# Attention and mixture-of-experts block: one pass over a batch cut into four equal stages

## The diff under test

The step for a batch becomes four stages of 11 units. Every unit of a stage has a unit of max scores, one of transposed scores and, at six places, a piece of weighted values: group 3 of batch b with scores of group 0 of b and values of group 3 of b-1, then groups 0, 1 and 2 of batch b+1 with groups 1, 2 and 3 of b. The transposes, q, k, v, projection, router, ranks, both layer norms, routing and the parts are put between single units. The first two of the four query and key blocks (half 0 of the heads) are computed in stage 4 of the step before, their stacks are stored and loaded at the start of the step, and stage 2 waits for them; half 1 is computed in stage 1, loaded behind the maxima's rows in stage 2, and awaited at stage 4. The scatters of a batch move one step later, between masks. A piece of values waits only for the masks of its own units. The experts' weights come in quarters during the last two steps; VectorE makes half of the high parts, and the last two quarters' low parts stand behind the whole routing of the last batch. A PSUM bank's turn is given by one list of uses (mv_order, ma_order). Some waits lose the no-op behind them.

The diff, cut to the order of the work (the comments name the engine):

```diff
 # SyncE
+            def store_parts(n, half):
+                for side in range(2):
+                    sp.wait_ge(low_ready, 4 * n + 2 * half + side + 1)
+                    sp.dma_start(parts_d[n % 2, side, :, half * 8:(half + 1) * 8, :, :].rearrange("s h d t -> (h d) s t"),
+                                 parts[:, 2 * side + half, :, :]).then_inc(half_stored[half], 16)
+            def load_stacks(n, half):
+                wait(sp, st_full, ST_UNITS * (NG * (n - 2) + 2 * half + 2))
+                sp.wait_ge(half_stored[half], 32 * (n + 1))
+                hs = slice(8 * half, 8 * half + 8)
+                for side, stack, order in ((0, q_stack, Q_PARTS), (1, k_stack, K_PARTS)):
+                    for g, part in enumerate(order):
+                        sp.dma_start(stack[DH * g:DH * (g + 1), n % 2, hs, :],
+                                     parts_d[n % 2, side, part, hs].rearrange("h d t -> d h t")).then_inc(half_loaded[n % 2][half], 16)
...
+            def body(b):
+                core, post, nxt, ahead = flags(b)
+                n = b + 1
+                if nxt:
+                    store_parts(n, 0)
+                    load_stacks(n, 0)
+                if b + 3 < B:
+                    sp.wait_ge(mv_full, MV["X1", n] + 1)
+                    load_x(b + 3, n % 2, x_loaded[n % 2])
+                if nxt:
+                    store_parts(n, 1)
+                if core:
+                    wait(sp, ln2_applied, NT * (b - 1))
+                    sp.wait_ge(x1_stored[b % 2], 16 * (b // 2 + 1))
+                    sp.dma_start(x_res[:, b % 2, :, :], x_v[b]).then_inc(res_loaded[b % 2], 16)
+                if b == B - 1:
                     sp.wait_ge(st_full, ST_UNITS * NG * (B - 1))
+                    load_experts(1)
+                if core:
+                    load_maxima(b, 1)
+                if nxt:
+                    load_stacks(n, 1)
+                if post:
+                    sp.wait_ge(mv_done, MV["J1", b - 1] + 1)
+                    sp.dma_start(out_v[b - 1], x_res[:, 1 - b % 2, :, :]).then_inc(x1_stored[1 - b % 2], 16)
+                if b == B - 2:
+                    sp.wait_ge(st_full, ST_UNITS * (NG * b + 2))
                     load_experts(0)
+                if b == B - 1:
+                    for q in (2, 3):
+                        sp.wait_ge(st_full, ST_UNITS * (NG * b + 2 * q - 2))
+                        load_experts(q)
+                if nxt:
+                    load_maxima(n, 0)
...
 # TensorE
+                if piece in (0, 2, 4):
+                    pe.wait_ge(masked, ST_UNITS * at + max(where[hh, j][0] for hh in range(GH)) + 1)
...
-                before = dict(maxima=(s.b, s.par, 2) if core else None, values=(s.b - 1, np_, 3) if post else None)
-                mixed(s, units[:3], **before)
-                if core:
-                    max_transposes(s, s.b, 0)
-                mixed(s, units[3:6], **before)
-                if post:
-                    o_transposes(s, s.b - 1, 2)
-                mixed(s, units[6:], **before)
...
-                between = ((3, o_transposes, (s, s.b - 1, 3)), (5, attn_transposes, (s, 0)), (7, attn_transposes, (s, 1)),
-                           (9, project, (s, 0)), (S_UNITS, project, (s, 1)))
-                u0 = 0
-                for u1, stage, args in between:
-                    if core:
-                        mixed(s, units[u0:u1], maxima=(s.b, s.par, 3), scores=0)
-                    if post:
-                        stage(*args)
-                    u0 = u1
-                if pre:
-                    x_transposes(s, 0)
-                    x_transposes(s, 1)
-                if core:
-                    max_transposes(s, s.b, 1)
-                if pre:
-                    for i in range(4):
-                        qk(s, i)
-                if pre:
-                    v(s, 0)
-                    v(s, 1)
-                if post:
-                    y_transposes(s, 0)
-                    y_transposes(s, 1)
-                for u in units:
-                    if core:
-                        mixed(s, (u,), scores=1, values=(s.b, s.par, 0))
-                    if post and 1 <= u <= NT:
-                        router(s, u - 1)
-                if core:
-                    o_transposes(s, s.b, 0)
-                if post:
-                    ranks(s)
-                if pre:
-                    pe.wait_ge(half_loaded[np_][0], 16 * 12 * (s.half + s.par + 1))
-                mixed(s, units, maxima=(n, np_, 0) if pre else None, scores=2 if core else None,
-                      values=(s.b, s.par, 1) if core else None)
-                if core:
-                    o_transposes(s, s.b, 1)
-                mixed(s, units, maxima=(n, np_, 1) if pre else None, scores=3 if core else None,
-                      values=(s.b, s.par, 2) if core else None)
...
+            def body(b):
+                core, post, nxt, ahead = flags(b)
+                n = b + 1
+                for u in range(S_UNITS):
+                    mixed(u, maxima=(b, 3) if core else None, scores=(b, 0) if core else None,
+                          values=(b - 1, 3) if post else None)
+                    if post and u == 1:
+                        o_transposes(b - 1, 2)
+                    if nxt and u == 3:
+                        qk(n, 2)
+                    if nxt and u == 6:
+                        qk(n, 3)
+                if nxt:
+                    pe.wait_ge(half_loaded[n % 2][0], 16 * 12 * (n // 2 + 1))
+                for u in range(S_UNITS):
+                    mixed(u, maxima=(n, 0) if nxt else None, scores=(b, 1) if core else None,
+                          values=(b, 0) if core else None)
+                    if post and u == 1:
+                        o_transposes(b - 1, 3)
+                    if core and u == 2:
+                        max_transposes(b, 1)
+                    if post and u == 4:
+                        attn_transposes(b - 1, 0)
+                    if post and u == 5:
+                        attn_transposes(b - 1, 1)
+                    if post and u == 7:
+                        project(b - 1, 0)
+                    if post and u == 8:
+                        project(b - 1, 1)
+                    if nxt and u == 9:
+                        v(n, 0)
+                for u in range(S_UNITS):
+                    mixed(u, maxima=(n, 1) if nxt else None, scores=(b, 2) if core else None,
+                          values=(b, 1) if core else None)
+                    if core and u == 1:
+                        o_transposes(b, 0)
+                    if nxt and u == 3:
+                        v(n, 1)
+                    if post and u == 8:
+                        y_transposes(b - 1, 0)
+                    if post and u == 9:
+                        y_transposes(b - 1, 1)
+                    if post and u == 10:
+                        router(b - 1)
+                if nxt:
+                    pe.wait_ge(half_loaded[n % 2][1], 16 * 12 * (n // 2 + 1))
+                for u in range(S_UNITS):
+                    mixed(u, maxima=(n, 2) if nxt else None, scores=(b, 3) if core else None,
+                          values=(b, 2) if core else None)
+                    if ahead and u < KD:
+                        x_transposes(b + 2, u)
+                    if nxt and u == 2:
+                        max_transposes(n, 0)
+                    if core and u == 3:
+                        o_transposes(b, 1)
+                    if ahead and u == 5:
+                        qk(b + 2, 0)
+                    if post and u == 7:
+                        ranks(b - 1)
+                    if ahead and u == 8:
+                        qk(b + 2, 1)
...
 # GpSimd
+            def body(b):
...
+                late = b >= 2
+                if core:
+                    mask_probs(b, 0, (0, 1))
+                if late:
+                    scatter(b - 2, (0, 1))
+                if core:
+                    mask_probs(b, 0, (2, 3))
+                if nxt:
+                    low_part(n, 2)
...
+                if core:
+                    mask_probs(b, 3, (2, 3, 4, 5))
+                if ahead:
+                    low_part(b + 2, 0)
+                if core:
+                    mask_probs(b, 3, (6, 7, 8, 9))
+                if ahead:
+                    low_part(b + 2, 1)
...
 # VectorE
+                for u in range(S_UNITS):
+                    if core:
+                        maxima(b, 3, u)
+                    if u in (0, 2, 4, 5, 8, 9, 10):
+                        go_on(ln1, 1)
+                    if post and u == 1:
+                        normalise(b - 1, 2)
+                    if nxt and u == 3:
+                        qk_rest(n, 2)
+                    if nxt and u == 6:
+                        qk_rest(n, 3)
...
+            for b in range(-1, B + 1):
+                body(b)
+                if b == B:
+                    split_low(2)
```

(223 more changed lines are left out.)

558 lines of the change are left out of this document (221 added, 337 removed).

## The program it belongs to

```python
x = x + attention(layernorm(x))          # causal, scale 16 ** -0.5
x = x + moe(layernorm(x))

def attention(x):                        # x: (8, 512, 256)
    q, k, v = split(x @ c_attn_w + c_attn_b)          # 16 heads of 16
    weights = softmax(where(causal, q @ k.T * scale, -inf))
    return (weights @ v) @ c_proj_w + c_proj_b

def moe(x):                              # tokens: (4096, 256)
    logits = tokens @ router_w.T
    vals, idx = top_k(logits, 2); gates = softmax(vals)
    h = gelu(tokens @ w1[e]); y = h @ w2[e]           # w1: 256x512, w2: 512x256
    return sum over the two chosen experts of gate * y
```

## Where the time went without the edit

| what | value |
|---|---|
| median of 3 runs | 966.69 us |
| the profiled execution's own time | 965.84 us |
| its span in the profile | 964.1 us |
| mean granted TensorE clock (1.00 is full) | 0.89 |
| busy: TensorE | 788.4 us (82%) |
| busy: VectorE | 584.7 us (61%) |
| busy: ScalarE | 421.5 us (44%) |
| busy: GpSimd | 388.5 us (40%) |

### Its profile

The page is one execution under the profiler, slowest core; times in us unless marked ns, Lnnn a source line. Parts: engine busy times, 40 slices in busy tenths (PEclk is TensorE's granted clock), DMA queues, the critical chain, the costliest instruction groups (busy, mean ns, idle before and its releaser), DMA issues.

```text
span 964.1 us, 18620 instructions
## 1 busy us (share of the span) xinstructions
PE 788.4 (82%) x5841; PEld 524.9 (54%) x5842; DVE 584.7 (61%) x1549; ACT 421.5 (44%) x825; POOL 388.5 (40%) x534
## 2 busy tenths in 40 slices
PE   4289688998998998998798796851799999999992
PEld 3135246446446446446346344331688888888882
DVE  4986478588588588588587484248244444444441
ACT  3107434544544544544544443643344444444441
POOL 4704122362362362362362352457144434444342
PEclk9659789699799799799899797865799999999997
DMA  3943912922923923923922925044244334444342
GB/s 109 164 76 95 106 46 89 132 90 91 130 90 97 124 89 98 123 89 100 121 68 93 128 79 187 1 158 159 66 70 81 66 66 77 76 67 74 66 66 28
DMA packets 88933, 90.06 MB, mean 93 GB/s; under 512 B 10753, under 2 KB 84482, under 8 KB 88866
## 3 DMA queue, kind: packets, MB, share of 16 engines
q1 hardware_dynamic: 75362, 71.16, 37.1%
q0 software_dynamic: 13504, 18.03, 10.7%
HBM read 52.78 MB, written 35.99 MB: 92 GB/s over the span
## 4 chain that ended last, share of the span: by engine, by line
PE 65%; DVE 14%; DMA 7%; ACT 4%; issue 4%; SPq 3%; POOL 2%; POOLq 0%; DVEq 0%; ACTq 0%
PE ps L667 11%; PE ps L685 10%; PE ps L482 9%; PE ps L519 8%; PE ps L505 8%; DMA k_stack<-parts_d 4%; DVE mx L954 4%; PE ps L555 3%; PE ps L676 3%; PE ps L461 3%; PE ps L484 3%; SPq L395 2%; PE ps L571 2%; PE ps L659 2%; DVE rest L937 2%
## 5 line engine op out<-in xcount | busy, mean ns | idle before, releaser
L954 DVE TENSOR_REDUCE mx<-ps 128x1 f32<-128x512 f32 (+3 forms) x352 | 216.0, 638 | 69.9 <-PE ps L484 66.5
L755 ACT ACTIVATE probs<-ps 128x512 f32<-128x512 f32 x320 | 181.3, 597 | 141.4 <-PE ps L505 140.5
L1290 POOL TENSOR_SCALAR_AFFINE_SELECT probs<-probs 128x256 f32<-128x256 f32 (+1 forms) x320 | 114.9, 363 | 282.8 <-ACT probs L755 280.2
L482 PE MATMUL ps<-k_stack,q_stack 96*128 96x256 bf16 (+3 forms) x512 | 149.7, 328 | 51.9 <-DMA k_stack<-parts_d 34.8
L1362 POOL DMA_INDIRECT out_rows<-y_sb,rows_sb x72 | 111.9, 1554 | 171.0 <-DMA out_rows<-y_sb,rows_sb 115.0
L505 PE MATMUL ps<-q_stack,k_stack 99*128 99x512 bf16 (+3 forms) x512 | 132.0, 330 | 0.4
L482 PEld LDWEIGHTS ps<-k_stack,q_stack 96*128 96x128 bf16 x512 | 50.7, 100 | 132.0 <-DVE mx L954 68.6
L519 PE MATMUL ps<-probs,v_aug 128*32 128x256 f32 (+1 forms) x1536 | 121.6, 394 | 0.9 <-POOL probs L1290 0.9
L484 PE MATMUL ps<-mask_bf,ident_bf 128*128 128x128 bf16 x512 | 106.5, 233 | 0.0
L1200 DVE TENSOR_TENSOR eT_lo<-ps,eT_hi 128x256 fp32r<-128x256 f32 x72 | 30.6, 425 | 104.3 <-ACT eT_hi L838 104.3
L685 PE MATMUL ps<-w_hi,hT_hi 128*128 x288 | 86.4, 300 | 1.1 <-DVE hT_lo L1207 1.1
(11 more groups left out here) (153 smaller groups left out, 1447.6 us busy)
## 6 DMA issues: line engine op xcount, KB each, us to landing
parts_d<-parts SPq DMA_DIRECT2D x32, 384.0 KB, 2.5
q_stack<-parts_d SPq DMA_DIRECT2D x96, 128.0 KB, 7.8
k_stack<-parts_d SPq DMA_DIRECT2D x96, 128.0 KB, 11.2
rows_sb<-rows_d SPq DMA_DIRECT2D x72, 129.0 KB, 2.1
x_in<-in_L_attn_x SPq DMA_DIRECT2D x8, 512.0 KB, 4.2
x_res<-in_L_attn_x SPq DMA_DIRECT2D x8, 512.0 KB, 5.2
out_rows<-x_res SPq DMA_DIRECT2D x8, 512.0 KB, 4.3
q_stack<-in_L_ffn_w SPq DMA_DIRECT2D x2, 2048.0 KB, 11.2
```

What stands on the lines that cost most here:

```text
L482: pe.matmul(bank[:, c0:c0 + width], q_stack[0:SROWS, par, h, i * P:(i + 1) * P], k_stack[0:SROWS, par, h, 0:width], start=True, stop=False)
L755: act.activation(probs[:, g % 2, u, :], ps[:, BANK_ST + u % 2, :], ACT.Exp, scale=SCALE).then_inc(exp_done, 1)
L954: dve.tensor_reduce(mx[:, i, h:h + per], bank.rearrange("p (h k) -> p h k", h=per), AX, ALU.max).then_inc(max_taken, 1)
L1290: pool.affine_select(out=view, in_=view, compare_op=ALU.is_ge, fill=0.0, base=0, pattern=pattern, channel_multiplier=-1).then_inc(masked, 1)
```

## Forecast, written ahead of the run

The slower of TensorE and VectorE in each stage was to bound a step: 62 us plus 2 for coupling and 3 for stacks, 67 us. Seven steps save 34 us, the tail 9: 966.7 - 34 - 9 = 924 us, range 904 to 948.

## Measured

The edit cost 0.58% of the run time.

| | before | after |
|---|---|---|
| median, 20 runs each | 966.5 us | 973.9 us |
| ratio after to before, 95% interval | | 1.0058 (1.0034 to 1.0082) |
| span of the profiled execution | 964.1 us | 971.6 us |
| first exponential of the first batch | 71.4 us | 73.7 us |
| first exponential of the last batch | 575.9 us | 578.1 us |

The changed kernel is 0.6% slower. Seven steps take 504.5 us before and 504.4 after, and the routing of the last batch ends at the same time. All of the difference lies between that and the first tile of the experts: 20 us before, 28 after.

A forecast was written before the change was run, and what follows sets the result against it.

The forecast's parts named there:

- TensorE's own work is about 58 us a step: In each attention step: TensorE's 64.1 us busy less 6.1 us, taking the 12.90 us slow-clock stretch at full clock.
- stages that add up to 62: In each step: TensorE and VectorE alternate as the slower engine by stage; the stage maxima sum to about 62 us.
- 2 us for the two-bank coupling: In each attention step: 2 us added to the sum of stage maxima for the coupling through two banks.
- A new wait of 3 us a step for the stacks of half 0.: At stage 2: stacks are needed one stage plus two units after their high part, but land after 20.0 us; 3 us charged.
- The low parts go behind the routing and overlap the scatters, 9 us.: After the last batch: 8.80 us of low parts leave the chain ahead of the routing, giving about 9 us.
- The strongest way to a slower kernel, 972 us.: Stacks' wait grows to 8 us a step, clock falls, step 74 us, tail's 9 us won: 972 us; slower given 0.05.

## Review

### Why the prediction was wrong

The prediction was 924 us, from 34 us won over seven steps and 9 us at the end. Measured were 973.9 us against 966.5. The main cause of that outcome is in two parts. The slowdown itself is four VectorE instructions, the last low parts of the experts' weights, that were put in front of the table of tiles: with them behind it the kernel took 964.4 us, 9.5 us less. And the steps, which were to pay for the change, did not get shorter: a step in the middle took 73.6 us against 72.3, where 67 had been forecast.

Per step, in four steps in the middle, from the traces (us):

| | before | after |
|---|---|---|
| TensorE busy | 63.3 | 63.1 |
| TensorE waits for maxima | 1.9 | 8.0 |
| TensorE waits for the stacks | 1.2 | 1.2 |
| all its other waits | 5.9 | 1.3 |
| step | 72.3 | 73.6 |

The change did remove what it aimed at, 4.6 us a step of waits on the separate work, and brought in 6.1 us of waits for maxima.

- **"TensorE's own work is about 58 us a step", and from it stages that add up to 62.** This step failed. The 58 us were the work at full clock, with the slow stretch (12.90 us at a granted clock of 0.53) counted as a cost that would go when the gap before it went. It did not go: TensorE was busy 63.1 us a step, at a mean granted clock of 0.92 as before. By the trace's clock records, four falls in the four steps (three of 13.7 us and one of 6.8) have become eleven, none longer than 6.8 us, and the sum is about 12 us a step in both. Nor did the stages alternate between the engines: in the step that was read TensorE was the busier in all four, with 64.9 us in sum. Stage 3 shows one fall: with waits of 0.7, 1.6 and 1.0 us for maxima TensorE was busy 3.60 us of 7, at full granted clock (2.4 GHz), and in the 7 us that follow the mean is 0.75, half of the time at 1.2 GHz.

```profile
401.00:408.00 7.00, 3.60 (x36) 1.55 (x35) 6.79 (x20) 4.35 (x8) 3.64 (x5) 1.00 0.00 0
408.00:415.00 7.00, 6.79 (x58) 4.71 (x57) 3.08 (x8) 2.85 (x5) 0.82 (x2) 0.75 0.01 2
```

  (Stretch, its length, busy time of TensorE, its weight loads, VectorE, ScalarE and GpSimd, granted clock, DMA share, GB/s.) The Trainium skill, in "TensorE: Matmul & The Clock Gate", section "A second HAM failure mode: psum-queue depth-cycling", describes a kernel in which TensorE "micro-idles between MM groups frequently enough" for the clock to go up and down; this trace agrees: the clock fell here behind three waits of which none is longer than 1.64 us.
- **2 us for the two-bank coupling.** This term was mis-sized: TensorE waited 8.0 us a step for maxima. VectorE takes its instructions in order. It stood 13.8 us a step before pieces (the rest of q and k, a residual, a low part) whose product TensorE was still making, the maxima behind them were late, and TensorE, at most two units ahead, stopped. Moving those reads one unit later removed all 13.8 us but only 2.3 of the 8.0. Cutting VectorE's reductions to a quarter of their columns left 4.1. So the order of the pieces is one part of these waits and the length of the maxima another, and neither alone is most of them.
- **"A new wait of 3 us a step for the stacks of half 0."** This step failed in that the wait is not new. TensorE waited 4.6 us for the stacks in the four steps before the change and after it, and 18.1 and 19.2 us over all seven; with a quarter of the stacks' bytes moved the old order too fell from 965.2 to 952.1 us. The mechanism behind the term was right, and matters more than its size. From the second query and key block over its parts, the store (2.52 us) and twelve loads to stage 2 it is 20.4 us, with one stage between, so whatever shortens the stage turns into waiting for the load. With the reads one unit later the wait for the stacks rose to 5.4 us a step (about 0.9 of that because the store, too, then starts later), and only 5.3 us were won in the whole run. With a quarter of the bytes the changed kernel took 952.4 us, and with both edits 934.7, 39.2 us less than without them, where the parts alone add up to 26.8.
- **"The low parts go behind the routing and overlap the scatters, 9 us."** This step failed by its sign. The low parts had stood on the chain for 8.80 us, but TensorE needed 7.3 us of that time for the transposes and the router's products, which the routing waits for as well. At most 1.4 us could be won there, and the norm ahead of it ended 1.3 us later than before: the routing ended at 660.3 us against 660.5. In their new place the low parts cost their whole length. The table of tiles is made on VectorE too and now stood behind them, with the pad rows and the table's store and load waiting for it, and from the end of the routing to the first tile it took 28.0 us, not 20.
- **The strongest way to a slower kernel, 972 us.** Its number came out close by luck. It had the wait for the stacks grow to 8 us a step, a step of 74 us, and the 9 us at the end won. The wait was 1.2 us, the time of the middle steps went to maxima, and the end lost 8 us.

What stays open: which of the small waits brings about each single fall of the clock; why 5.7 us a step of waiting for maxima stay when the reads stand one unit later; and why the last batch's norm ended 1.3 us later. The changed kernel with later reads and its low parts behind the table was not run.

### What to carry to other kernels

When separate work is spread between the units of a two-bank pipeline, put each engine's read of a product a unit behind the one after which it is made. Here that removed 13.8 us a step of VectorE's waiting, and won 5.3 us alone and 17.8 with the loads made small. Before such a change look for the loop of store and load that the shortened part closes, since it takes back what the order wins: two limits that stand side by side hide a part of each other's worth (5.3 and 21.5 us alone, 39.2 together). Do not count a stretch at the low clock as won when the gap ahead of it is spread: here the same sum of slow time came back in smaller pieces. And before work is moved off a path, ask what else the next step waits for, since only the difference is won (1.4 us here, not 8.8), and follow everything that stands behind its new place on the same engine.

### What the runs showed of the hardware

A VectorE instruction on 128 x 4 values that usually takes 0.16 us took 1.94 us in stage 3, and ended within 0.01 us of GpSimd's addition of the projection's bias (timeline of the changed kernel):

```profile
402.57 0.55 DVE L989 TENSOR_REDUCE mx<-ps 128x1 f32<-128x384 f32 x1
403.03 1.94 DVE L932 SCALAR_TENSOR_TENSOR rs<-rs 128x4 f32<-128x4 f32 x1
```

```profile
402.60 2.36 POOL L1424 TENSOR_TENSOR x_res<-x_res,bproj 128x1024 f32<-128x1024 f32 x1
```

The maximum before it, which reads from PSUM, ran beside the same addition at its usual 0.55 us. Before the change too such a step was held up (1.08 us at 374.00, beside GpSimd's addition from 373.89 to 375.06), but no maximum stood behind it; now the next maximum queues behind the held one, and one of TensorE's waits of 1.6 us follows it. The Trainium skill, in "SBUF — State Buffer", section "Terms", says of the shared port pair of VectorE and GpSimd that it is "held for the full instruction" and the loser fully blocks; the trace agrees for this pair of instructions.

The kernel before the change has the opposite case. GpSimd's copy of 128 x 1024 values began at 647.14, just after the first of VectorE's four low parts (646.89), and ended 0.9 us after the last of them (655.79). In the changed kernel, with VectorE idle beside it, the same copy took 1.04 us:

```profile
647.14 9.54 POOL L1331 COPY pay<-pay 128x1024 f32<-128x1024 f32 x1 [8.80 <-DVE pay L914]
```

```profile
648.37 1.04 POOL L1433 COPY pay<-pay 128x1024 f32<-128x1024 f32 x1 [6.47 <-DVE pay L951]
```

It cost nothing here, as the scatters, which come next on GpSimd, start only behind the routing, at 661.29.
